# A mixer with residuals summed in PSUM, and a softmax tail in two halves

**Trace summary.** How to read it: one execution, slowest core, us unless ns; L and a number is a source line. 1 busy time by engine, 2 the same in 40 slices (tenths; PEclk the granted TensorE clock), 3 DMA queues, 4 the chain that set the end, 5 groups by cost and what they waited for, 6 DMA issues and landing times. The chain is left out here.

```text
span 341.4 us, 6387 instructions; the slowest of 8 cores (339.6 to 341.4 us)
## 1 busy us (share of the span) xinstructions
PE 292.9 (86%) x2506; PEld 158.7 (47%) x2506; DVE 218.3 (64%) x494; ACT 206.3 (60%) x359; POOL 103.9 (30%) x150
## 2 busy tenths in 40 slices
PE   0667645999999998899995999799999998899995
PEld 0531523433233243477783797233232344377775
DVE  3787966379788214686566456469889404597554
ACT  1058100368798933999872211276889862899890
POOL 2582213959888003122122032501101001112211
PEclk9999555899999999999998669999999999999999
DMA  4449400000000000000000000000000000000001
GB/s 91 91 95 269 140 0 2 1 1 1 2 2 2 0 2 0 2 1 2 2 3 0 0 2 2 2 0 0 2 0 4 2 2 0 0 2 2 0 2 33
DMA packets 11948, 6.49 MB, mean 19 GB/s; under 512 B 3176, under 2 KB 10896, under 8 KB 11920
## 3 DMA queue, kind: packets, MB, share of 16 engines
q1 hardware_dynamic: 11920, 6.10, 7.0%
HBM read 5.83 MB, written 0.26 MB: 18 GB/s over the span
## 5 line engine op out<-in xcount | busy, mean ns | idle before, releaser
L992 DVE TENSOR_REDUCE s_mx<-s_raw 128x2 f32<-128x1024 f32 x64 | 75.5, 1219 | 12.5 <-PE s_raw L1138 12.1
L1066 ACT ACTIVATE s_prob<-s_low 128x512 f32<-128x512 f32 x128 | 67.4, 605 | 6.4 <-PE s_low L1171 5.9
L1332 DVE TENSOR_TENSOR e_h_lo<-e_h_full,e_h_hi 128x512 bf16<-128x512 f32 x48 | 32.7, 690 | 27.7 <-ACT e_h_full L1435 27.6
L1428 ACT ACTIVATE e_h_hi<-e_hid,m_b 128x512 bf16<-128x512 f32 x64 | 47.6, 743 | 4.0 <-PE e_hid L1454 2.5
L1435 ACT ACTIVATE e_h_full<-e_hid,m_b 128x512 f32<-128x512 f32 x64 | 47.6, 743 | 0.0
L1468 PE MATMUL e_yps<-m_w_hi,e_h_hi 128*128 128x128 bf16 x232 | 41.5, 219 | 1.0 <-POOL e_h_lo L1513 1.0
L1470 PE MATMUL e_yps<-m_w_hi,e_h_lo 128*128 128x128 bf16 x232 | 41.5, 219 | 0.0
L1469 PE MATMUL e_yps<-m_w_lo,e_h_hi 128*128 128x128 bf16 x232 | 41.5, 219 | 0.0
L1171 PE MATMUL s_low<-s_q,s_k 32*128 32x512 bf16 x128 | 38.7, 379 | 2.4 <-ACT s_q L1056 2.4
L1513 POOL TENSOR_TENSOR e_h_lo<-e_h_full,e_h_hi 128x512 bf16<-128x512 f32 x16 | 18.6, 1160 | 70.1 <-ACT e_h_full L1435 70.1
L1185 PE MATMUL s_av<-s_prob,m_v_wide 128*32 128x256 f32 x512 | 39.2, 389 | 0.8 <-ACT s_av_s L1071 0.6
(11 more groups left out here) (331 smaller groups left out, 526.0 us busy)
## 6 DMA issues: line engine op xcount, KB each, us to landing
w_raw<-in_L_ffn_W SPq DMA_DIRECT2D x16, 256.0 KB, 5.9
m_x<-in_L_attn_x SPq DMA_DIRECT2D x1, 256.0 KB, 3.0
mx_phases<-in_L_attn_pos_phases SPq DMA_DIRECT2D x1, 256.0 KB, 6.5
out_x<-m_x SPq DMA_DIRECT2D x1, 256.0 KB, 2.5
m_w_g<-in_L_attn_Wg SPq DMA_DIRECT2D x1, 128.0 KB, 3.4
mx_w_raw<-in_L_ffn_weight SPq DMA_DIRECT2D x1, 64.0 KB, 2.5
m_ffn_bias<-in_L_ffn_bias SPq DMA_DIRECT2D x1, 64.0 KB, 5.6
m_w_pv<-in_L_attn_Wpv SPq DMA_DIRECT2D x1, 64.0 KB, 3.3
```

The source lines that it names most:

```text
L992: dve.tensor_reduce(mx[:, i, h:h + 2], raw[raw_turn(m) % 2][:, :, :], AX.X, ALU.max, negate=True)\
L1066: act.activation(prob[:, prob_slot(g, i) + first + place, :], low[low_turn(m, place) % 3][:, :], ACT.Exp)\
L1332: dve.tensor_tensor(h_lo[:, e % SETS, c, :], h_full[:, c, :], h_hi[:, e % SETS, c, :], ALU.subtract)\
L1428: act.activation(h_hi[:, e % SETS, c, :], hid[n % 4][:, :], ACT.Gelu_apprx_tanh, bias=m.b1[:, e, c:c + 1])
```

**Starting point.**

| what | value |
|---|---|
| median of 3 runs | 345.0 us |
| the profiled execution's time, and its span | 343.36 us, 341.4 us |
| TensorE busy | 292.9 us (86%) |
| VectorE busy | 218.3 us (64%) |
| ScalarE busy | 206.3 us (60%) |
| GpSimd busy | 103.9 us (30%) |
| mixer's last addition starts | after 56.8 us |
| first softmax tail | from 122.5 to 134.8 us |
| granted TensorE clock, mean of the core | 0.94 |

**Computes.**

```python
x = x + 0.5 * ffn(layernorm(x))        # ternary weight, threshold 0.7 * mean|w|, alpha, bias
x = x + mixer(layernorm(x))            # below; it adds its own input once more
x = x + 0.5 * ffn(layernorm(x))
x = x + 0.5 * block(x)                 # softmax attention, 16 heads, then 8 experts, top 2
x = x + linear_attention(x)
x = x + 0.5 * block(x)

def mixer(x):
    pos_values = x @ Wpv + bpv
    pos_ret = (pos_cos * cumsum(pos_cos * pos_values) + pos_sin * cumsum(pos_sin * pos_values)) / sqrtD
    key_ph = tanh(x @ Wk + bk) * pi
    kv_values = x @ Wkv + bkv
    value_gates = sigmoid(gelu(concat(x, shift1(x)) @ Wg1 + bg1) @ Wg2 + bg2)
    kv_mem_cos = cumsum(shift1(cos(key_ph)) * kv_values * value_gates)   # kv_mem_sin likewise
    gate_cumsum = maximum(cumsum(value_gates), 1.0)
    kv_ret = (cos(key_ph) * kv_mem_cos + sin(key_ph) * kv_mem_sin) / (sqrt(gate_cumsum) * sqrtD)
    bw = softmax(gelu(x @ Wb1 + bb1) @ Wb2 + bb2)
    blended = bw[..., 0:1] * pos_ret + bw[..., 1:2] * kv_ret
    return x + (layernorm(blended) * ln_g + ln_b) @ Wo + bo

def block(x):
    h = layernorm(x, ln1_g, ln1_b)
    x = x + softmax(q(h) @ k(h).T / sqrt(8)) @ v(h) @ Wo
    return x + moe(layernorm(x, ln2_g, ln2_b))   # the two best of eight experts of 128x512x128
```

**Modification.** In the mixer, the residual and the bias are put into the PSUM bank by matmuls with the identity and with a row of constants, and the product is summed on them; norms read the bank. Cosine and sine parts are summed by TensorE as they are turned. The gate's cumulative sum is a matmul with a triangular matrix over columns of 128 tokens. The ternary weight is turned first and made ternary afterwards. Loads are put into other groups and another order, biases are loaded as single rows, transposed halves of two tiles are copied by themselves, and some fillers are added. In the softmax stage the last group's values, their copies, divisions and transposes, the output product, the second norm and its split go in two halves of 256 tokens, each with its own banks; the residual is put in by a matmul; and in the last steps both shifted scores come ahead of the other work of their step. The tail's fillers go from 24 to 15.

```diff
         x_loaded = signal("x_loaded", 16)
-        tern_loads = [(w_raw[:, :], a["L0_ffn_weight"]),
-                      (alpha[:, :], a["L0_ffn_alpha"].partition_broadcast(P)),
-                      (m.ffn_bias[:, :], a["L0_ffn_bias"].partition_broadcast(P))]
+        w_loaded = signal("w_loaded", 16)
+        tern_loads = [(alpha[:, :], a["L0_ffn_alpha"].partition_broadcast(P)),
+                      (m.ffn_row[:, :], a["L0_ffn_bias"].unsqueeze(0))]
...
-        mixer_loads = [(m.w_g1[:, :, :], a["L0_attn_Wg1"].rearrange("(s d) n -> d s n", s=2)),
-                       (m.w_pv[:, :], a["L0_attn_Wpv"]),
+        mixer_loads = [(m.w_pv[:, :], a["L0_attn_Wpv"]),
+                       (m.w_g1[:, :, :], a["L0_attn_Wg1"].rearrange("(s d) n -> d s n", s=2)),
+                       (m.w_mk[:, :], a["L0_attn_Wk"]),
                        (m.w_b1[:, :], a["L0_attn_Wb1"]),
-                       (m.w_mk[:, :], a["L0_attn_Wk"]),
...
-            def position_retrieval():
-                dve.wait_ge(pv_done.sem, pv_done.at())
-                dve.wait_ge(tables.sem, tables.at())
-                dve.tensor_tensor(cos_in[:, :], pv[:, :], m.pos_cos[:, :], ALU.mult).then_inc(pos_in.sem, 1)
-                dve.tensor_tensor(sin_in[:, :], pv[:, :], m.pos_sin[:, :], ALU.mult).then_inc(pos_in.sem, 1)
+            def position_memory():
+                dve.wait_ge(mixer_loaded.sem, mixer_loaded.at())
+                dve.wait_ge(pv_ps.sem, pv_ps.at())
+                for n, (dst, table) in enumerate(((cos_in, m.pos_cos), (sin_in, m.pos_sin))):
+                    dve.wait_ge(tables.sem, tables.at() if n == 0 else tables.at(1))
+                    dve.scalar_tensor_tensor(out=dst[:, :], in0=pv_bank[:, :], scalar=m.b_pv[:, 0:1], in1=table[:, :],
+                                             op0=ALU.add, op1=ALU.mult).then_inc(pos_in.sem, 1)
...
                 for n, (dst, src, table) in enumerate(((cos_in, pos_c, m.pos_cos), (sin_in, pos_s, m.pos_sin))):
                     dve.wait_ge(pos_mem.sem, pos_mem.at(n + 1))
                     dve.tensor_tensor(dst[:, :], src[:, :], table[:, :], ALU.mult).then_inc(pos_mul.sem, 1)
-                dve.wait_ge(pos_mul.sem, pos_mul.at())
-                dve.tensor_tensor(pos_c[:, :], cos_in[:, :], sin_in[:, :], ALU.add).then_inc(pos_done.sem, 1)
...
         def _(pe):
-            def turn(k, src, out):
-                for i in range(NT):
+            def keep_busy(times, where):
+
+                for _ in range(times):
+                    pe.matmul(where[:, :], m.ident_bf[:, :],
+                              m.m_split[:, 0, :, :, :].rearrange("p t h c -> p (t h c)"), start=True, stop=True)
+
+            def turn(k, src, where, c):
+                for i in range(2 * c, 2 * c + 2):
                     pe.wait_ge(z_done[k].sem, z_done[k].at(i + 1))
-                    last = pe.transpose(out[:, i * P:(i + 1) * P], src[:, i, :], m.ident[:, :])
+                    last = pe.transpose(in_bank(where, i), src[:, i, :], m.ident[:, :])
                 last.then_inc(zt_ps[k].sem, 1)

-            def tokens_by(w, k, done):
-
-                pe.wait_ge(zt_done[k].sem, zt_done[k].at())
-                for i in range(NT):
-                    pe.matmul(bank[i][:, 0:D], m.u_t[:, 1 + i * P:1 + (i + 1) * P], w[:, :], start=True, stop=True)\
-                        .then_inc(done.sem, 1)
-
-            pe.wait_ge(ident_done.sem, ident_done.at())
-            pe.wait_ge(constants.sem, constants.at(7))
+            def add_rows(where, src):
+
+                pe.matmul(where[:, 0:HALF], m.ident[:, :], src.rearrange("p t d -> p (t d)"),
+                          start=True, stop=False, skip_group_check=True)
+
+            def add_bias(where, row, factor, opens=False):
+
+                for i in range(2):
+                    pe.matmul(where[:, i * D:(i + 1) * D], factor, row, start=opens and i == 0, stop=False,
+                              skip_group_check=True)
+
+            def tokens_by(w, k, where, done):
...
+            pe.wait_ge(split_done.sem, split_done.at())
+            keep_busy(4, pv_bank)
+            pe.wait_ge(x_loaded.sem, x_loaded.at())
+            add_rows(x_bank[0], m.x[:, 0:2, :])
+            pe.wait_ge(constants.sem, constants.at())
             pe.wait_ge(abs_done.sem, abs_done.at())
             pe.matmul(small_bank[:, 0:1], mean_w[:, :], w_row[:, :], start=True, stop=True).then_inc(mean_ps.sem, 1)
+            pe.wait_ge(w_loaded.sem, w_loaded.at())
+            pe.transpose(w_bank[:, 0:P], w_raw[:, :], m.ident[:, :]).then_inc(weff_ps.sem, 1)
+            add_rows(x_bank[1], m.x[:, 2:4, :])
+            pe.wait_ge(ones_done.sem, ones_done.at())
+            pe.wait_ge(tern_loaded.sem, tern_loaded.at())
+            add_bias(x_bank[0], m.ffn_row[:, :], half)
+            turn("a", z, turn_bank, 0)
             pe.wait_ge(phase_loaded.sem, phase_loaded.at())
             transpose_tiles(pe, phase_bank, phases, m.ident[:, :]).then_inc(phases_ps.sem, 1)
-            pe.wait_ge(tern_done.sem, tern_done.at())
-            pe.transpose(weff_bank[:, 0:P], w_tern[:, :], m.ident[:, :]).then_inc(weff_ps.sem, 1)
-            turn("a", z, bank[0])
+            add_bias(x_bank[1], m.ffn_row[:, :], half)
+            turn("a", z, turn_bank, 1)
             pe.wait_ge(weff_done.sem, weff_done.at())
-            tokens_by(m.w_eff, "a", ffn_ps["a"])
+            tokens_by(m.w_eff, "a", x_bank, ffn_ps["a"])
+
             pe.wait_ge(rows_done.sem, rows_done.at())
...
                       start=True, stop=True).then_inc(cols_ps.sem, 1)
-            turn("u", u, bank[0])
+            keep_busy(6, pv_bank)
+            turn("u", u, turn_bank, 0)
+            turn("u", u, turn_bank, 1)
             pe.wait_ge(mixer_loaded.sem, mixer_loaded.at())
             pe.wait_ge(zt_done["u"].sem, zt_done["u"].at())
-            pe.matmul(bank[1][:, :], m.w_mk[:, :], tokens, start=True, stop=True).then_inc(kt_ps.sem, 1)
...
+            def turned_sum(out, first, second, ready, done):
+
+                for n, src in enumerate((first, second)):
+                    pe.wait_ge(ready.sem, ready.at(n + 1))
+                    for i in range(NT):
+                        last = pe.matmul(out[:, i * P:(i + 1) * P], src[:, i * P:(i + 1) * P], m.ident[:, :],
+                                         start=(n == 0 and i == 0), stop=(n == 1), skip_group_check=True)
+                last.then_inc(done.sem, 1)
+
+            turned_sum(pv_bank, cos_in, sin_in, pos_mul, pos_ret_ps)
...
+            pe.matmul(phase_bank[:, 0:NT], m.causal[:, :], gate_one[:, :], start=True, stop=False, skip_group_check=True)
+            for n in range(1, NT):
+                last = pe.matmul(phase_bank[:, n:NT], m.ones[:, :], gate_one[:, 0:NT - n], start=False,
+                                 stop=(n == NT - 1), skip_group_check=True)
+            last.then_inc(gcum_ps.sem, 1)
+            turned_sum(turn_bank[0], sin_in, cos_in, key_mul, key_ret_ps)
...
+            pe.wait_ge(scal_done.sem, scal_done.at())
+            for c in range(2):
+                add_rows(out_bank[c], base[:, pair_of(c), :])
+                add_bias(out_bank[c], m.bo_row[:, :], one)
+            turn("bl", z, x_bank, 0)
+            turn("bl", z, x_bank, 1)
+            tokens_by(m.w_o, "bl", out_bank, out_ps)
+            pe.wait_ge(pw_done.sem, pw_done.at())
+            pe.wait_ge(bl_done.sem, bl_done.at())
+            for c in range(2):
+                add_bias(last_bank[c], m.ffn_row[:, :], half, opens=True)
+            turn("c", z, x_bank, 0)
+            turn("c", z, x_bank, 1)
+            tokens_by(m.w_eff, "c", last_bank, ffn_ps["c"])
...
+        last_av = [av[:, 0:HALF], raw[1][:, 1, 0:HALF]]
+        last_turned = [raw[1][:, 0, 0:HALF], raw[0][:, 1, 0:HALF]]
+        mid_bank = [low[0][:, 0:HALF], av[:, 0:HALF]]
+        out_bank = [raw[0][:, 0, 0:HALF], low[2][:, 0:HALF]]
         h_bank, k_out, q_out = raw[0][:, 0, :], raw[0][:, 1, :], raw[1][:, 0, :]
...
+            dve.wait_ge(av_part.sem, av_part.at())
+            dve.tensor_copy(av_s[:, HALF:S], last_av[1]).then_inc(avs_second.sem, 1)
             for c, pair in enumerate(PAIRS):
+                divide(NG - 1, last_turned[c], pair, NG + c)
+
+
+            for c, pair in enumerate(PAIRS):
+                dve.wait_ge(wo_ps.sem, wo_ps.at(c + 1))
...
-                    dve.bn_stats(st[:, i, :], m.y[:, i, :]).then_inc(stats2.sem, 1)
+                    dve.bn_stats(st[:, i, :], out_bank[c][:, i % 2 * D:(i % 2 + 1) * D]).then_inc(stats2.sem, 1)
...
+                dve.tensor_scalar(z[:, i, :], out_bank[i // 2][:, i % 2 * D:(i % 2 + 1) * D], mv[:, i, 0:1],
+                                  rs[:, 2, i:i + 1], ALU.subtract, ALU.mult).then_inc(z2_done.sem, 1)
+            for c, pair in enumerate(PAIRS):
+                dve.tensor_copy(m.y[:, pair, :], tile3(out_bank[c], NT // 2)).then_inc(y2_done.sem, 1)
+
+            for c in range(2):
```

(134 more changed lines are left out.)

395 lines of the change are left out of this document (204 added, 191 removed).

**Predicted.** The kernel was taken as a chain of stages, where time saved in mixer or softmax tails moves all that follows. Gains 6 + 2.5 + 6 = 14.5 us, less 2.5 kept back, give 345 - 12 = 333 us, range 328 to 338.

**Outcome.** New time over old: 1.0126, so slower.

| | before | after |
|---|---|---|
| median | 344.9 us (6 runs, 344.04 to 345.27) | 350.27 us (6 runs, 346.40 to 350.57) |
| ratio after / before | | 1.0126, 95% interval 1.0079 to 1.0173 |

The kernel became slower: by 5.4 us on the medians, by 1.3% in the ratio. The ratio counts only executions that are in the faster of the chip's two states by the spans of the cores, two of the six after the change, so it is not the quotient of the medians (1.016). In each of the six executions some cores ran at a lower granted TensorE clock (0.85 to 0.87 on the mean of the core), and which cores differed from one execution to the next. Of the kernel before there are 19 timed executions in this study: 13 have a list of cores, where the lowest mean clock is 0.921, and the other six took 345.27 us at most. So the low clock belongs to the result and is not left out of it.

A forecast was written before the change was run, and what follows sets the result against it.

The forecast's parts named there:

- fillers precede it: Ahead of the position memory in the mixer: fillers help it start near 21.5 us, within the 6 us gain.
- that rival: Both expert stages: fewer tail fillers, TensorE at 0.50 for 16 us, some 8 us each, near 347 us; slower 0.05.
- the 2.5 us that the forecast kept back: Whole kernel: 2.5 us held back from the summed 14.5 us gain for new bank waits.
- The opening and the position memory: Mixer's start: opening waits go (3.5 us), position memory starts near 21.5 for 27.79 us; 6 us in all.
- The wait for TensorE's sums: Position memory to blend: first key product waits for TensorE's sums by matmul, VectorE loses additions and a scan; nothing counted.
- From the blend to the mixer's end: Late mixer: residual additions, row copies and a slowed normalization go, TensorE gets about 4 us of matmuls; net gain 2.5 us.
- The tails: Two softmax tails, 3 us each: overlapping halves 1.5, additions off VectorE about 0.5, last copies and subtraction about 1.

**Why the prediction was wrong.**

**The main cause.** The change puts ten filler matmuls in the mixer, ahead of its five wide float32 products. With them TensorE stands at full clock when the products begin; all five then run at 1.02 to 1.10 us (core 0), and at their end, at 18 us, the granted clock of some pairs of cores drops to 0.81 and is no higher, with stretches at 0.50 between, until 178 us. Such a core took 15.7 us more than an undisturbed one from the first softmax stage to the second. With the ten fillers taken out and nothing else changed, the kernel took 333.05 us for 350.27, and no core was slow. The kernel before with the same ten fillers took 358.89 us for 344.37. With the ten fillers moved behind the products it took 334.28 us. With only the first four left it took 332.98 us, and in the traced execution the first products were at half clock again; one execution of four, without a trace, took 351.96 us. So it is shown that fillers ahead of the products bring on the low clock. That the five products at full clock are what does it, and not other work near them, agrees with every trace: with zeros as their weights, three executions of four took 332.4 to 333.2 us. But the fourth took 370.56 us, so that step is supported and not proven, and so is current as the cause.

**The step that failed.** The prediction counted the mixer's fillers as a gain ("fillers precede it") with no cost. It did weigh the clock as the way to a slower time, but in the wrong place and direction: fewer fillers in the softmax tails, and a fall to 0.50 in the experts, 16 us. With the changed softmax stage alone, whose tails have fifteen fillers for 24, the kernel took 341.07 us for 344.37 and left every core at 0.929 or more. The clock fell to 0.81, not to 0.50, and by more filler work, not less. That the price, 17.2 us, is near the 16 us of that rival is chance, as the mechanism was another; a slower time was given a chance of 0.05. The rival's 347 us also leaves out the 2.5 us that the forecast kept back: from 333 us it would be 349 us.

**The opening and the position memory: 6 us, right as a sum of two errors.** The prediction gave the start of the position memory 6 us and counted nothing from there to the blend, the product in which the two branches are weighted. On an undisturbed core the position memory starts at 20.17 us for 27.79 on the slowest core before (7.6 us earlier), and the blend 6.3 us earlier; on the means of eight cores it is 8.3 and 5.5 us. The wait for TensorE's sums, named and left uncounted, is there: VectorE idles 0.87 us ahead of the first key product, and 3.33 us ahead of the blend where it was 0.84, while TensorE sums at a clock of 0.50. So 1.3 us of the start's gain, 2.9 us on the means, is lost on the way to the blend.

**From the blend to the mixer's end: 2.5 us, nearly right.** From the blend to the first softmax copy it took 17.68 us for 19.69 (43.05 to 62.74 before, 36.74 to 54.42 after): 2.0 us, and 2.6 us on the means of eight cores.

**The tails: 6 us, the term that was mis-sized.** With the changed softmax stage alone the kernel gained 3.3 us (interval 2.1 to 6.5). The rows say the same with less doubt. On the undisturbed core, from the copy of the last values to the first operation on the output, 0.9 us were won, where 1.5 were predicted; in the norm, 0.7 for 0.5; and in the last copies and subtraction, 0.6 for 1.0. Halves overlap, but a ScalarE operation on 256 columns still takes 0.57 us where one on 512 took 0.78, so from the first start to the last end four of them need 1.94 us where two needed 1.44. Of these 2.15 us some 0.4 were lost again between the stage's start and the tail (61.93 us for 61.50), so a tail gave 1.7 us where 3 were predicted.

**The sum.** By the measured terms the work itself gives 8.3 us up to the first softmax copy and 3.3 us in the tails, 11.6 us, and the kernel without its mixer fillers gave 344.37 - 333.05 = 11.3 us, where 12 were predicted. The forecast of the work was good as a sum, in part by luck: the tails gave 2.7 us less than their term, and the 2.5 us kept back for new bank waits covered that. What the fillers did to the clock was left out, and it outweighs the work.

**What to carry to other kernels.**

A filler is not free: what it changes is the clock at which the next real matmuls run, and on eight cores at once a faster block can be answered with a lower clock for the next 160 us. Fill only where a row shows that a faster clock moves something on the path, and weigh what it moves (here the softmax stage began about 1 us earlier with the ten fillers, and they cost 17.2 us), and compare the clocks of all the cores over several executions before and after. Where a rewritten kernel loses on some cores and gains on others, read the cores at the full clock for what the work gives and the cores at the lower clock for what the clock takes: they are two results.

**What the runs showed of the hardware.**

- A third level of the granted clock, 0.81, beside 0.50 and 1.00. It began at 17.8 to 18.4 us in the kernel after and at 23.6 to 25.4 us in the kernel before with fillers, each time within 1 us of the end of the wide products, and it ended at 178 us and at 183 to 184 us while TensorE was as busy as ever.
- The low level lasted as long in both kernels, whatever stage ran: 158.8 to 160.0 us on each of the ten cores that show it in a trace, with stretches at 0.50 between. The two cores of a pair began and ended it within 0.2 us of each other, read in stretches of 0.2 us. Why it lasts so long was not found.
- It strikes pairs of cores (0 and 1, 2 and 3, and so on), one to three pairs at a time, and other pairs in the next execution, though all eight cores run the same program with the wide products at full clock. Why one pair is struck and another isn't was not found. Nor is it separated whether the rate of the products or their overlap on several cores counts.
- Dense matmuls alone do not bring it on: in the kernel before the clock is 0.99 or 1.00 on all eight cores from 62 to 120 us, with TensorE busy for 54.9 to 55.9 of 58 us.
- The granted clock of the view says 1.00 from the start of the trace, while the durations say half clock: four fillers of 512 columns take 1.89 us at 2.06 us, where six take 1.47 us on core 0 at 10.25 us, and two passes of a wide product 2.05 us at 16 us where they take 1.02 later. Until the first change of the clock in a trace, durations must be read instead.
